# A two-step attention kernel: row sums taken from a column of ones in TensorE's products, normalised on GpSimd

## The chip, the cores and the metric

The kernel runs on one core of one Trainium2 chip. The metric is the device time of one execution in microseconds (us). A core has TensorE (PE: matmuls, transposes against an identity, and their weight loads, PEld), VectorE (DVE), ScalarE (ACT), GpSimd (POOL) and SyncE (SP, which issues the loads and stores here). They run side by side, each through its own instruction stream, and wait for one another on semaphores.

## The reference

The inputs are `x` (3327 x 128) and a sparse adjacency `adj` (3327 x 3327). `R` is `adj` plus the identity, divided by its row sums. Two steps are taken on two feature tables that both start as `x`:

```python
for n in range(STEPS):                              # STEPS = 2
    q, k = Xa @ W1.T @ W2.T, Xa @ W3.T
    probs = softmax(q @ k.T)                        # 3327 x 3327
    A = probs, a row's largest kept until 0.9 of its mass, the rest 0
    A = A / maximum(A.sum(-1, keepdims=True), 1e-12)
    Xf = R @ Xf
    Xa = A @ Xa
    Z = Z + Xf @ U1[n].T + Xa @ U2[n].T
```

The output is a layer norm of `x + Z` with gain and bias, added to `x` and normalised again. In the kernel the exponentials are not divided by the softmax's sum; a row's normalisation by the sum of what it keeps covers that.

## The kernel before

Rows are cut into 26 tiles of 128, and two tiles make a pair, so each step has 13 pairs (numbered 0 to 12 here). For a pair, TensorE forms the logits, ScalarE stores them in one of the buffers `E` and later takes their exponentials in place (`e_ready`). VectorE does the rest of the top-p choice:

- *Maxima:* MAX8 over runs of a row (line 748, 32 columns in step two) for the next pair, mixed into the search of the present one.
- *Search* (`search`, first instruction line 830): seven coarse trials of a threshold on 832 candidates, each two SCALAR_TENSOR_TENSOR with an accumulator (line 799) and three small instructions (lines 807 to 809); then finer trials, and a flag that the sequencer reads to branch. Rows that the search can't settle go through `level` first.
- *Mask* (`settle`): in step two four MATCH_REPLACE8 a tile take out ties (line 1122), and then one SCALAR_TENSOR_TENSOR over 128x3328 zeroes everything under the threshold in place (line 1124). Its accumulator gives the row's sum of kept exponentials, which a separate DVE_READ_ACCUMULATOR writes out; `a_ready` counts the tiles. After the pair's second tile VectorE waits for both, takes the maximum with `LEAST` (line 1152) and the reciprocal `a_inv` (line 1153).

TensorE works on *units*. An A unit (attention, one row tile) turns the masked tile in 26 transposes (line 530, `turn`), which ScalarE copies out (line 650), and multiplies the 26 blocks by the features (line 551, `multiply`). An R unit does the same with `adj`, whose rows SyncE loads into `S` and to whose diagonal GpSimd adds the identity (line 412). The order is written out: in step two a body per pair has its two A units and then four R units (pairs 0 to 4), three (5 to 11) or none (12). Products for step one use `X0`, which has a column of ones behind its 128 features, so that an R unit of step one yields its row sums as column 129. Step two's features are `YA` (attention) and `YF` (R units).

When a unit's products are done, ScalarE's `store_sums` copies them out of the accumulator's bank: in step one to `new_x` (line 669, or 667 for R units, unscaled, 129 columns), in step two to `part_h` (line 671), scaled by `a_inv` or `row_inv` a row. GpSimd's `add_part` then adds `part_h` to `H` (line 448) and counts `h_taken`; ScalarE's next copy but one waits for that. GpSimd does the units in their order, with the diagonal of the R unit after next in between. For an R unit of step one it has `save`: the inverse of the row sum by `inverse` (four one-element instructions a row, lines 423 to 426, each waited for through `then`), two scalings of 128x128 by it (lines 436 and 438) and an add (line 437).

After the last units VectorE takes layer norm statistics over three groups of tiles (line 1166), ScalarE takes square roots (line 708) and normalises (line 714), and VectorE applies gain and bias (lines 1190 and 1191). The statistics of the last two tiles wait for all adds of GpSimd.

Of the kernel before, what the change touches and what calls it, by code (L numbers as in the profile page):

```python
# [6 lines left out]
def gnn_top_p_kernel(nc, x, adj, W1, W2, W3, U1, U2, ln_g, ln_b, out):  # L7
# [6 lines left out]
    P = 128  # L14
# [172 lines left out]
    with ctx:  # L187
# [10 lines left out]
        YF = sb("YF", [P, NT, D])  # L198
        YA = sb("YA", [P, NT, D])
        H = sb("H", [P, NT, D])  # L200
# [15 lines left out]
        new_x = sb("new_x", [P, 2, D + 1])  # L216
        part_h = sb("part_h", [P, 2, D])
        scaled = sb("scaled", [P, D])
# [163 lines left out]
        def _(pool):  # L382
# [10 lines left out]
            pool.memset(above[:, 0:1], 0.0).then_inc(setup_done, 1)  # L393
            pool.memset(minus_one[:, :], -1.0).then_inc(setup_done, 1)
            pool.memset(carry[:, :, 0:1], 0.0).then_inc(setup_done, 1)
            pool.memset(carry[:, :, 1:8], 1.0).then_inc(setup_done, 1)
# [3 lines left out]
                      allow_small_or_imprecise_dtypes=True).then_inc(setup_done, 1)  # L400
            pool.wait_ge(setup_done, 13)
            pool.wait_ge(ident_ready, 1)
# [25 lines left out]
            def save(u):  # L428

                z = u.j % 2  # L430
                if u.kind == "R":
                    pool.wait_ge(sums_ready, u.k + 1)
                    d = row_inv[:, u.t:u.t + 1]
                    inverse(d, new_x[:, z, D:D + 1])
                    pool.wait_ge(out_emptied, u.j + 1)
                    then(pool.tensor_scalar(scaled[:, :], hy[:, z, 0:D], d, None, ALU.mult))
                    pool.tensor_tensor(H[:, u.t, :], scaled[:, :], H[:, u.t, :], ALU.add)
                    pool.tensor_scalar(YF[:, u.t, :], hy[:, z, D:2 * D], d, None, ALU.mult).then_inc(y_saved, 1)
                else:
                    pool.wait_ge(out_emptied, u.j + 1)  # L440
                    pool.tensor_tensor(H[:, u.t, :], hy[:, z, 0:D], H[:, u.t, :], ALU.add)
                    pool.tensor_copy(YA[:, u.t, :], hy[:, z, D:2 * D]).then_inc(y_saved, 1)

            def add_part(u):
                pool.wait_ge(sums_ready, u.k + 1)
                if u.m:
                    pool.wait_ge(h_taken, u.m)
                pool.tensor_tensor(H[:, u.t, :], part_h[:, u.m % 2, :], H[:, u.t, :], ALU.add).then_inc(h_taken, 1)  # L448

# [14 lines left out]
        def _(pe):  # L464
# [50 lines left out]
            last.then_inc(u_turned, 1)  # L515
            pe.wait_ge(setup_done, 13)

# [15 lines left out]
            def multiply(g):  # L533
                u, c, slot = seq_unit[g], seq_chunk[g], seq_slot[g]
                width = D + 1 if u.s == 0 and u.kind == "R" else D
                if u.s == 0:
# [51 lines left out]
        def _(act):  # L588
# [15 lines left out]

            act.wait_ge(setup_done, 13)
            for c in range(NCH):
# [45 lines left out]
            def store_sums(u):  # L652
# [6 lines left out]
                act.wait_ge(blk_used, u.end)  # L659
                if u.kind == "A":  # L660
                    gp = u.s * NPAIR + u.pair
                    act.wait_ge(inv_ready, gp + 1)
                    scale = a_inv[:, gp % 2, u.x:u.x + 1]
                elif u.s:
                    scale = row_inv[:, u.t:u.t + 1]
                if u.kind == "R" and u.s == 0:
                    ins = act.activation(new_x[:, u.j % 2, :], ps[:, 0:D + 1], ACT.Copy)
                elif u.turned:
                    ins = act.activation(new_x[:, u.j % 2, 0:D], ps[:, 0:D], ACT.Copy, scale=scale)
                else:  # L670
                    ins = act.activation(part_h[:, u.m % 2, :], ps[:, 0:D], ACT.Copy, scale=scale)  # L671
                ins.then_inc(sums_ready, 1)
# [53 lines left out]
        def _(dve):  # L726
# [92 lines left out]

            def search(link, s, par):  # L820
                n = NC[s]
# [10 lines left out]
                link.post(v.tensor_scalar(two(DROPZ), z, DROP, None, ALU.mult))  # L832
                link.post(v.tensor_scalar(two(LEAST), z, 1e-12, None, ALU.mult))
                link(v.tensor_tensor(two(BUDGET), csum[:, par, :], z, ALU.subtract))
# [226 lines left out]

            dve.wait_ge(setup_done, 13)
            dve.sem_clear(s_max)
# [13 lines left out]
            for s in range(STEPS):  # L1077
                runs.finish()
                for p in range(NPAIR):
# [9 lines left out]
                    link = Chain(s_search, runs, fill, 8 if s else 0)  # L1089
                    search(link, s, par)  # L1090

# [16 lines left out]
                    def settle():  # L1108
# [9 lines left out]
                        for xx in range(2):  # L1118
                            if s:
                                for k in range(MATCH):  # L1120
                                    back = e[:, xx, k * MW:(k + 1) * MW][:, ::-1]
                                    link.post(v.match_replace(back, gone[:, xx, k, :], back, 0.0))  # L1122
                                dve.wait_ge(s_tie, link.n)
                            v.scalar_tensor_tensor(out=e[:, xx, :], in0=e[:, xx, :], scalar=one(TSTAR, xx), in1=e[:, xx, :],  # L1124
                                                   op0=ALU.is_ge, op1=ALU.mult, accum_out=one(SUM, xx)).then_inc(a_ready, 1)

# [3 lines left out]
                    with dve.If(code > 0):  # L1130
# [13 lines left out]
                        else:  # L1144
                            by_tile()
                            settle()
                    link = Chain(s_tie)
                    if gp >= 2:
                        q = gp - 2
                        dve.wait_ge(sums_ready, a_unit[q // NPAIR, 2 * (q % NPAIR) + 1].k + 1)  # L1150
                    dve.wait_ge(a_ready, 2 * gp + 2)
                    link(v.tensor_tensor(two(SUM), two(SUM), two(LEAST), ALU.max))
                    v.reciprocal(a_inv[:, par, :], two(SUM)).then_inc(inv_ready, 1)

# [73 lines left out]
```

## Time and profile before

| | |
|---|---|
| median of 3 runs | 1553.54 us (1553.44 to 1553.98) |
| profiled execution | 1554.54 us, its span 1552.8 us |
| busy: VectorE | 1386.8 us, 89% of the span |
| busy: TensorE | 1222.1 us, 79%, weight loads 1035.3 us |
| busy: ScalarE | 893.1 us, 58% |
| busy: GpSimd | 197.2 us, 13% |
| step two, search of pair 0 to pair 12's last mask | 463.68 to 1501.27 us |

The span is the profiled execution from its first to its last instruction; what is left to its own time lies around the program. Engines wait for one another in turns, so a share of busy time says little by itself: the chain of work that ended last, followed back from the end, says which engine set the pace in which stretch. Busy time counts an instruction from its start to its end, and neighbours on VectorE overlap by their start and drain; the distance from one start to the next is what an instruction takes of the engine.

### The profile page before, as it was taken

Reading aid. Unit: us, or ns where it says so; the run is one execution under the profiler, and the core shown is the slowest. Engines: PE = TensorE matmul, PEld = TensorE weight load, DVE = VectorE, ACT = ScalarE, POOL = GpSimd, SP = SyncE. Lnnn points to the kernel's source line nnn. Section 1 sums busy time; section 2 is a strip of 40 time slices with the busy share of each in tenths; the row PEclk is TensorE's granted clock in tenths of the full one; section 3 lists DMA queues with packets and bytes.
Section 4 is the critical chain, followed back from the end, with each engine's and each line's share of the span. In section 5 each row is a group of like instructions: output and inputs, shape, how many; then the busy total and the mean of one; then the engine's idle time right before and its main releaser. Section 6 shows DMA issues by size and latency. Waiting matters only on the chain.

```text
span 1552.8 us, 29309 instructions
## 1 busy us (share of the span) xinstructions
PE 1222.1 (79%) x9162; PEld 1035.3 (67%) x9162; DVE 1386.8 (89%) x7148; ACT 893.1 (58%) x1737; POOL 197.2 (13%) x357
## 2 busy tenths in 40 slices
PE   8889999999989988979797949367844819276970
PEld 3767777777768968778787848366744718265970
DVE  4779999999859899889898989999998989899984
ACT  4688887887765566565555535334642525335435
POOL 0300000000103414142312010000000101000000
PEclk9999999999999989899899979779887959688985
DMA  5100000000023505041313221203030301203101
GB/s 188 46 2 1 2 2 2 2 2 2 23 112 102 190 20 177 26 153 46 133 45 133 89 89 46 89 1 133 21 113 2 133 0 51 84 1 133 46 1 44
DMA packets 16589, 96.41 MB, mean 62 GB/s; under 512 B 1251, under 2 KB 8930, under 8 KB 9730
## 3 DMA queue, kind: packets, MB, share of 16 engines
q1 hardware_dynamic: 16384, 94.14, 17.4%
q8 instruction: 72, 1.18, 0.3%
q14 instruction: 133, 1.09, 0.2%
HBM read 92.43 MB, written 1.70 MB: 61 GB/s over the span
## 4 chain that ended last, share of the span: by engine, by line
PE 46%; DVE 39%; ACT 7%; issue 5%; DVEq 1%; POOL 0%; DMA 0%; SPq 0%; ACTq 0%; POOLq 0%
PE bank L551 24%; PE bank L530 10%; DVE junkC L799 10%; DVE cand L748 9%; PE bank L491 8%; DVE E L1122 4%; ACT E L625 3%; DVE E L1124 2%; PE bank L566 2%; DVE sub L952 1%; DVE slots L851 1%; ACT blkT L650 1%; DVE junkS L799 1%; ACT H L714 1%; DVE st L808 1%
## 5 line engine op out<-in xcount | busy, mean ns | idle before, releaser
L650 ACT ACTIVATE blkT<-bank 128x512 f32<-128x512 f32 (+1 forms) x728 | 411.9, 566 | 445.9 <-PE bank L530 441.1
L748 DVE MAX8 cand<-E 128x8 f32<-128x32 f32 (+1 forms) x2992 | 391.0, 190 | 12.3 <-ACT E L602 11.7
L551 PEld LDWEIGHTS bank<-X,blkT 128*128 128x128 f32 x2704 | 330.5, 192 | 102.1 <-ACT blkT L650 64.9
L551 PE MATMUL bank<-X,blkT 128*128 128x128 f32 (+1 forms) x2704 | 376.0, 282 | 13.1 <-ACT blkT L650 10.5
L530 PE MATMUL bank<-ident,E 128*128 128x128 f32 x1144 | 187.9, 291 | 220.7 <-DVE E L1124 220.7
L530 PEld LDWEIGHTS bank<-ident,E 128*128 128x128 f32 x1144 | 147.5, 152 | 223.8 <-DVE E L1124 222.4
L799 DVE SCALAR_TENSOR_TENSOR junkC<-cand,st 128x128 f32<-128x128 f32 (+1 forms) x416 | 285.0, 722 | 4.2
L530 PE MATMUL bank<-ident,S 128*128 128x128 f32 x1560 | 240.3, 274 | 1.8 <-POOL S L412 1.8
L491 PE MATMUL bank<-kT,Q 64*128 64x512 f32 (+1 forms) x728 | 197.2, 615 | 7.5 <-ACT E L602 6.9
L551 PE MATMUL bank<-YA,blkT 128*128 128x128 f32 x1352 | 190.0, 285 | 8.4 <-ACT blkT L650 8.4
L602 ACT ACTIVATE E<-bank 128x512 f32<-128x512 f32 (+1 forms) x308 | 158.2, 567 | 63.5 <-PE bank L491 62.6
L530 PEld LDWEIGHTS bank<-ident,S 128*128 128x128 f32 x1560 | 185.1, 141 | 5.2 <-POOL S L412 2.4
L551 PEld LDWEIGHTS bank<-YF,blkT 128*128 128x128 f32 x1352 | 163.7, 192 | 34.1 <-ACT blkT L650 26.5
L551 PE MATMUL bank<-YF,blkT 128*128 128x128 f32 x1352 | 182.8, 279 | 0.0
L551 PEld LDWEIGHTS bank<-YA,blkT 128*128 128x128 f32 x1352 | 175.5, 202 | 8.6 <-issue 8.6
L1124 DVE SCALAR_TENSOR_TENSOR E<-E,st 128x3328 f32<-128x3328 f32 x44 | 161.6, 3687 | 8.8 <-DVE flag_i L929 6.7
L625 ACT ACTIVATE E<-E,negm 128x1664 f32<-128x1664 f32 x88 | 146.8, 1670 | 0.0
L448 POOL TENSOR_TENSOR H<-part_h,H 128x128 f32<-128x128 f32 x52 | 38.2, 735 | 663.4 <-ACT part_h L671 663.4
L1122 DVE MATCH_REPLACE8 E<-gone,E 128x832 f32<-128x832 f32 x104 | 103.8, 1008 | 0.0
L491 PEld LDWEIGHTS bank<-kT,Q 64*128 64x128 f32 x728 | 56.5, 186 | 42.4 <-issue 26.8
L620 ACT ACTIVATE cand<-cand,negm 128x128 f32<-128x128 f32 (+1 forms) x52 | 35.6, 687 | 49.3 <-DVE negm L767 49.3
L566 PE MATMUL bank<-UT,newT 128*128 128x256 f32 x104 | 34.1, 412 | 32.7 <-ACT newT L676 32.7
(200 smaller groups left out, 1139.5 us busy)
## 6 DMA issues: line engine op xcount, KB each, us to landing
S<-in_adj_dram SPq DMA_DIRECT2D x50, 1663.5 KB, 7.0
S<-in_adj_dram SPq DMA_DIRECT2D x2, 1455.6 KB, 8.6
X<-in_x_dram SPq DMA_DIRECT2D x6, 256.0 KB, 5.1
out_dram<-H SPq DMA_DIRECT2D x2, 768.0 KB
S<-in_adj_dram SPq DMA_DIRECT2D x2, 194.9 KB, 9.2
u_in<-in_L_gnn_U_dram SPq DMA_DIRECT2D x4, 64.0 KB, 10.4
w_in<-in_L_gnn_W_dram SPq DMA_DIRECT2D x2, 32.0 KB, 2.2
X<-in_x_dram SPq DMA_DIRECT2D x1, 64.0 KB
```

Of the source, the lines that this page charges most:

```text
L448: pool.tensor_tensor(H[:, u.t, :], part_h[:, u.m % 2, :], H[:, u.t, :], ALU.add).then_inc(h_taken, 1)
L491: pe.matmul(lg_banks(q)[xx][:, 0:LW[c]], Q[h0:h1, p, :], kT[h0:h1, s, c * BANK:c * BANK + LW[c]], start=True, stop=True).then_inc(logits_r ...
L530: m = pe.transpose(BLK[early][slot][:, b * P:(b + 1) * P], src[:, j * P:(j + 1) * P], ident[:, :])
L551: m = pe.matmul(bank[int(u.acc)][:, 0:width], blkT[:, slot, b * P:(b + 1) * P], rhs[:, j, 0:width], start=(j == 0), stop=(j == NT - 1))
L566: m = pe.matmul(TOUT[:, 0:2 * D], newT[:, :], UT[:, n:n + 2, :], start=True, stop=True)
L602: act.activation(E[where_e[s, p]][:, xx, c * BANK:c * BANK + LW[c]], lg_banks(q)[xx][:, 0:LW[c]], ACT.Copy).then_inc(logits_done, 1)
L625: return act.activation(e[:, xx, lo:hi], e[:, xx, lo:hi], ACT.Exp, bias=negm[:, par, xx:xx + 1], scale=1.0, accum_out=Zh[:, par, xx, half: ...
L650: act.activation(blkT[:, slot, 0:w], BLK[early][slot][:, 0:w], ACT.Copy).then_inc(blk_done, 1)
L748: v.max(cand[:, par, xx, 8 * r:8 * r + 8], E[where_e[self.s, self.p]][:, xx, r * w:min((r + 1) * w, N)]).then_inc(s_max, 1)
L799: return v.scalar_tensor_tensor(out=out, in0=a, scalar=limit, in1=a, op0=ALU.is_lt, op1=ALU.mult, accum_out=total)
L1122: link.post(v.match_replace(back, gone[:, xx, k, :], back, 0.0))
L1124: v.scalar_tensor_tensor(out=e[:, xx, :], in0=e[:, xx, :], scalar=one(TSTAR, xx), in1=e[:, xx, :], op0=ALU.is_ge, op1=ALU.mult, accum_out= ...
```

## The change

In step two the attention products carry the column of ones: `YA` gets a 129th column of ones, set once at the start, and an A unit of step two multiplies 129 columns. The mask keeps its shape but has no accumulator there. VectorE's wait for the masks, maximum and reciprocal are left out in step two; `least` becomes a tile of its own, by pair. ScalarE copies 129 columns unscaled, without waiting for an inverse. GpSimd's `add_part` does, for an A unit, the maximum with `least`, the inverse (`inverse`, four instructions) and the scaling of 128x128 ahead of its add. VectorE gets a wait, at the start of the search, for the adds of the pair before last, as `least` is written again there. Step one is as it was.

```diff
-        YA = sb("YA", [P, NT, D])
+        YA = sb("YA", [P, NT, D + 1])
...
-        part_h = sb("part_h", [P, 2, D])
+        part_h = sb("part_h", [P, 2, D + 1])
+        least = sb("least", [P, 2, 2])
+        sum_inv = sb("sum_inv", [P, 2])
...
+            pool.memset(YA[:, :, D:D + 1], 1.0).then_inc(setup_done, 1)
...
             def add_part(u):
                 pool.wait_ge(sums_ready, u.k + 1)
                 if u.m:
                     pool.wait_ge(h_taken, u.m)
-                pool.tensor_tensor(H[:, u.t, :], part_h[:, u.m % 2, :], H[:, u.t, :], ALU.add).then_inc(h_taken, 1)
+                ps = part_h[:, u.m % 2, 0:D]
+                if u.kind == "A":
+                    total, d = part_h[:, u.m % 2, D:D + 1], sum_inv[:, u.x:u.x + 1]
+                    then(pool.tensor_scalar(total, total, least[:, (NPAIR + u.pair) % 2, u.x:u.x + 1], None, ALU.max))
+                    inverse(d, total)
+                    then(pool.tensor_scalar(ps, ps, d, None, ALU.mult))
+                pool.tensor_tensor(H[:, u.t, :], ps, H[:, u.t, :], ALU.add).then_inc(h_taken, 1)
...
-                width = D + 1 if u.s == 0 and u.kind == "R" else D
+                width = D + 1 if (u.s == 0) == (u.kind == "R") else D
...
-                if u.kind == "A":
-                    gp = u.s * NPAIR + u.pair
-                    act.wait_ge(inv_ready, gp + 1)
-                    scale = a_inv[:, gp % 2, u.x:u.x + 1]
+                if u.kind == "A" and u.s == 0:
+                    act.wait_ge(inv_ready, u.pair + 1)
+                    scale = a_inv[:, u.pair % 2, u.x:u.x + 1]
...
+                elif u.kind == "A":
+                    ins = act.activation(part_h[:, u.m % 2, :], ps[:, 0:D + 1], ACT.Copy)
                 else:
-                    ins = act.activation(part_h[:, u.m % 2, :], ps[:, 0:D], ACT.Copy, scale=scale)
+                    ins = act.activation(part_h[:, u.m % 2, 0:D], ps[:, 0:D], ACT.Copy, scale=scale)
...
-                link.post(v.tensor_scalar(two(LEAST), z, 1e-12, None, ALU.mult))
+                if s and p >= 2:
+                    dve.wait_ge(h_taken, a_unit[s, 2 * (p - 2) + 1].m + 1)
+                link.post(v.tensor_scalar(least[:, par, :], z, 1e-12, None, ALU.mult))
...
-                            v.scalar_tensor_tensor(out=e[:, xx, :], in0=e[:, xx, :], scalar=one(TSTAR, xx), in1=e[:, xx, :],
-                                                   op0=ALU.is_ge, op1=ALU.mult, accum_out=one(SUM, xx)).then_inc(a_ready, 1)
+                            if s:
+                                v.scalar_tensor_tensor(out=e[:, xx, :], in0=e[:, xx, :], scalar=one(TSTAR, xx), in1=e[:, xx, :],
+                                                       op0=ALU.is_ge, op1=ALU.mult).then_inc(a_ready, 1)
+                            else:
+                                v.scalar_tensor_tensor(out=e[:, xx, :], in0=e[:, xx, :], scalar=one(TSTAR, xx), in1=e[:, xx, :],
+                                                       op0=ALU.is_ge, op1=ALU.mult, accum_out=one(SUM, xx)).then_inc(a_ready, 1)
...
-                    link = Chain(s_tie)
-                    if gp >= 2:
-                        q = gp - 2
-                        dve.wait_ge(sums_ready, a_unit[q // NPAIR, 2 * (q % NPAIR) + 1].k + 1)
-                    dve.wait_ge(a_ready, 2 * gp + 2)
-                    link(v.tensor_tensor(two(SUM), two(SUM), two(LEAST), ALU.max))
-                    v.reciprocal(a_inv[:, par, :], two(SUM)).then_inc(inv_ready, 1)
+                    if s == 0:
+                        link = Chain(s_tie)
+                        if gp >= 2:
+                            dve.wait_ge(sums_ready, a_unit[s, 2 * (p - 2) + 1].k + 1)
+                        dve.wait_ge(a_ready, 2 * gp + 2)
+                        link(v.tensor_tensor(two(SUM), two(SUM), least[:, par, :], ALU.max))
+                        v.reciprocal(a_inv[:, par, :], two(SUM)).then_inc(inv_ready, 1)
```

## Rows read from the trace of the kernel before

**Rows 1.** The chain that ended last, whole span: start us, us, what.

```profile
759.93 2.25 PE bank L551 x20
...
838.56 6.67 ACT E L625 x8
846.14 2.11 DVE junkC L799 x4
...
1489.88 3.70 DVE E L1124 x2
1493.63 2.82 PE bank L530 x12
```

**Rows 2.** Busy time by engine and granted clock, one stretch of step two.

```profile
core 0: us, PE busy (x) PEld busy (x) DVE busy (x) ACT busy (x) POOL busy (x), PEclk, DMA share, GB/s
845.00:1494.00 649.00, 428.02 (x3384) 383.98 (x3385) 610.35 (x3213) 286.15 (x512) 41.84 (x65) 0.83 0.18 62
```

**Rows 3.** Timeline of VectorE, 925 to 942 us: start us, us, instruction.

```profile
933.48 3.69 DVE L1124 SCALAR_TENSOR_TENSOR E<-E,st 128x3328 f32<-128x3328 f32 x1
937.09 0.08 DVE L1124 DVE_READ_ACCUMULATOR E<-E,st 128x1 f32 x1
937.28 0.16 DVE L1152 TENSOR_TENSOR st<-st 128x2 f32<-128x2 f32 x1
...
937.69 0.16 DVE L830 TENSOR_TENSOR st<-Zh 128x2 f32<-128x2 f32 x1
```

**Rows 4.** Timeline of VectorE and GpSimd, 941 to 955 us.

```profile
942.09 0.52 POOL L448 TENSOR_TENSOR H<-part_h,H 128x128 f32<-128x128 f32 x1 [33.45 <-ACT part_h L671]
...
942.23 1.27 DVE L799 SCALAR_TENSOR_TENSOR junkC<-cand,st 128x832 f32<-128x832 f32 x1
...
943.54 0.16 DVE L807 TENSOR_TENSOR st<-st 128x2 f32<-128x2 f32 x1
...
944.14 1.08 DVE L799 SCALAR_TENSOR_TENSOR junkC<-cand,st 128x832 f32<-128x832 f32 x1
945.15 0.08 DVE L799 DVE_READ_ACCUMULATOR junkC<-cand,st 128x1 f32 x1
```

**Rows 5.** Timeline of VectorE and GpSimd, three places where GpSimd saves R units.

```profile
475.07 0.57 POOL L423 TENSOR_TENSOR row_inv<-new_x,minus_one 128x1 f32<-128x1 f32 x1 [24.09 <-ACT new_x L667]
...
475.39 1.08 DVE L799 SCALAR_TENSOR_TENSOR junkC<-cand,st 128x832 f32<-128x832 f32 x1
...
477.61 0.19 POOL L426 TENSOR_TENSOR row_inv<-row_inv,slack 128x1 f32<-128x1 f32 x1
...
553.11 1.27 POOL L436 TENSOR_SCALAR scaled<-hy,row_inv 128x128 f32<-128x128 f32 x1 [9.08 <-ACT hy L686]
...
553.94 0.20 DVE L807 TENSOR_TENSOR st<-st 128x2 f32<-128x2 f32 x1
...
554.63 1.17 DVE L799 SCALAR_TENSOR_TENSOR junkC<-cand,st 128x832 f32<-128x832 f32 x1
...
593.21 0.60 POOL L438 TENSOR_SCALAR YF<-hy,row_inv 128x128 f32<-128x128 f32 x1
```

**Rows 6.** Groups by shape: count, busy us, mean ns, idle before.

```profile
L551 PE MATMUL bank<-YA,blkT 128*128 128x128 f32 x1352 | 190.0, 285 | 8.4 <-ACT blkT L650 8.4
L551 PE MATMUL bank<-X,blkT 128*128 128x129 f32 x1352 | 185.5, 279 | 3.9 <-ACT blkT L650 3.9
...
L671 ACT ACTIVATE part_h<-bank,a_inv 128x128 f32<-128x128 f32 x26 | 9.5, 367 | 2.1 <-PE bank L551 1.9 <-issue 0.2
...
L667 ACT ACTIVATE new_x<-bank 128x129 f32<-128x129 f32 x26 | 7.3, 279 | 8.9 <-PE bank L551 8.7
...
L1160 DVE TENSOR_TENSOR X<-X,gb 128x3328 f32<-128x3328 f32 x1 | 3.6, 3627 | 0.0
```

**Rows 7.** Timeline: GpSimd and TensorE at pair 0's diagonal, GpSimd and VectorE at the end.

```profile
573.02 1.23 POOL L412 TENSOR_TENSOR S<-S,ident 128x128 f32<-128x128 f32 x1
...
583.82 0.60 PE L530 MATMUL bank<-ident,S 128*128 128x128 f32 x4
...
1513.53 0.45 POOL L448 TENSOR_TENSOR H<-part_h,H 128x128 f32<-128x128 f32 x1 [7.32 <-ACT part_h L671]
...
1520.23 1.76 DVE L1190 TENSOR_TENSOR H<-H,gb 128x1536 f32<-128x1536 f32 x1 [3.05 <-ACT H L714]
```

More of the change, by code:

```diff
@@ L400, in _ @@
                       allow_small_or_imprecise_dtypes=True).then_inc(setup_done, 1)
-            pool.wait_ge(setup_done, 13)
+            pool.wait_ge(setup_done, 14)
             pool.wait_ge(ident_ready, 1)
@@ L441, in save @@
                     pool.tensor_tensor(H[:, u.t, :], hy[:, z, 0:D], H[:, u.t, :], ALU.add)
-                    pool.tensor_copy(YA[:, u.t, :], hy[:, z, D:2 * D]).then_inc(y_saved, 1)
+                    pool.tensor_copy(YA[:, u.t, 0:D], hy[:, z, D:2 * D]).then_inc(y_saved, 1)
             def add_part(u):
@@ L515, in _ @@
             last.then_inc(u_turned, 1)
-            pe.wait_ge(setup_done, 13)
+            pe.wait_ge(setup_done, 14)
             def turn(g, early):
@@ L603, in store_logits @@
                                    ACT.Copy).then_inc(logits_done, 1)
-            act.wait_ge(setup_done, 13)
+            act.wait_ge(setup_done, 14)
             for c in range(NCH):
@@ L818, in smallest_kept, with search @@
                 return w, d
-            def search(link, s, par):
+            def search(link, s, p, par):
                 n = NC[s]
@@ L1059, in drop_ties @@
                 link(v.memset(excess[:, xx, :], 0.0))
-            dve.wait_ge(setup_done, 13)
+            dve.wait_ge(setup_done, 14)
             dve.sem_clear(s_max)
@@ L1089, in _ @@
                     link = Chain(s_search, runs, fill, 8 if s else 0)
-                    search(link, s, par)
+                    search(link, s, p, par)
                     if p + 1 < NPAIR:
```

## The prediction

> **What bounds the kernel now.** I read the chain of work that ended last first, then the timeline around one mask of step two, then the same stretch with GpSimd beside VectorE, and last the groups by shape for the durations of what is new.
>
> Step two has two stages with different limits. Up to 845 us the chain runs over TensorE and ScalarE; the reader is to see that it enters pair 5's search from ScalarE's exponentials at 838.56. From 846.14 to the last first-tile mask at 1489.88 every row of the chain is VectorE's, and only at 1493.63 does TensorE take over for the last two units [rows 1]. In that stretch VectorE is busy 610 of 649 us and TensorE 428 [rows 2]. So a microsecond taken from VectorE between 846 and 1490 counts in full, and one taken before 845 counts nothing. Pairs are numbered 0 to 12; the searches of pairs 5 to 12 lie in the VectorE stretch, and with them the first-tile masks of pairs 5 to 12 (8) and the second-tile masks of pairs 5 to 11 (7). Pair 12's second mask is not on the chain: TensorE is still multiplying the first tile.
>
> **What VectorE loses in work.** [Rows 3] show the end of pair 5. The second mask starts at 933.48, its accumulator read at 937.09; then come the maximum (937.28), the reciprocal and, at 937.69, the first instruction of the next search. The maximum waits for the mask to end; the next search's first instruction waits only for exponentials that were done long before.
>
> *The accumulator read.* The mask takes 3.61 us from its start to that of its read (937.09 less 933.48); the trial on 832 elements takes 1.01 (945.15 less 944.14) [rows 3, 4]. The difference, 2.60 us over 2496 elements, is 1.04 ns an element; 832 of them are 0.87 us, so main instruction and read have 0.14 us fixed between them. I give the read half, 0.07 us; its own row of 0.08 bounds it above, nothing below (a read wholly under the next instruction).
>
> *The tail of a pair.* With the two small instructions gone, nothing makes the sequencer wait for the mask, so the next search's first instruction can be queued behind it: its start moves from 937.69 to 937.09 less 0.07, that is 0.67 us. The lower bound is 0.41 (937.69 less 937.28, the two small instructions alone), if the queue does not run ahead over the branches.
>
> Sum on VectorE: 8 first masks by 0.07 are 0.56, 7 second masks by 0.67 are 4.69, together 5.25 us. In the lower case it is 7 by 0.41, 2.87 us.
>
> **What GpSimd gains in work, and what that costs VectorE.** Each of the 26 attention units of step two gets a maximum, four instructions of the inverse and a scaling of 128x128, each waited for, ahead of the add. Nobody waits for the sums in that stretch: the next unit's partial sums need the add of two units before, and the new wait of VectorE, early in a search, is for the adds of two pairs before. What the chain of waits cannot hide is that GpSimd's work delays VectorE's while both run.
>
> [Rows 4] show it for the add as it is now: it starts at 942.09, and the trial beside it takes 1.27 us where the next one takes 1.08, so 0.19. For the new instructions I take the saves of step one's R units, which use the same helper. The one-element power takes 0.57 us at 475.07, and the trial that starts inside it at 475.39 takes its usual 1.08: nothing. (The other one-element ones take 0.19, as at 477.61, and a scaling that waits for nobody 0.60, as at 593.21.) The scaling of 128x128 issued at 553.11 waits out a trial (1.27 us) and then lies beside the three small instructions: from 553.94 to the next trial at 554.63 is 0.69, where undisturbed it is 0.60 (943.54 to 944.14): 0.09 [rows 4, 5]. So I take 0.10 us a unit, the 0.01 for the five one-element instructions. In the VectorE stretch lie the units of pairs 4 to 11, 16 of them, all beside trials as the one at 942.09 (each would wait out several, some 6 us a unit): 16 by 0.10 are 1.6 us. Bounds: nothing, if the scalings fall beside other work; and 0.19 more for each unit, what the add costs, 3.0 us.
>
> The Trainium skill (SBUF — State Buffer, section "Who interferes with whom") says that a VectorE instruction with two SBUF inputs contends with a GpSimd instruction that reads SBUF, and that the second to issue blocks until the first has finished. The rows agree that GpSimd waits out the trial, but not that VectorE waits out all of a GpSimd instruction: the power cost it nothing. By the rule's letter the sum is that of the second rival.
>
> **The other parts.** *TensorE:* the attention products of step two have 129 columns instead of 128. Of 20 matmuls in 2.25 us [rows 1] one has 0.113 us, a column at most 0.9 ns; on TensorE's part of the chain (pairs 0 to 4 and the last pair, 12 units of 26) that is at most 0.28 us. Below, nothing: step one's products of 129 columns have a mean of 279 ns and step two's of 128 columns one of 285 [rows 6]. I take 0.15.
> *ScalarE:* the copy of the sums loses its per-row scale. The unscaled copy of 129 columns takes 279 ns, the scaled one of 128 takes 367 [rows 6]. Only the last one lies on the chain, ahead of the square roots: 0.09 us less. Its dropped wait for the inverse was over long before.
> *VectorE's new wait* is satisfied a pair earlier; between nothing and 0.05 us a pair, I take 0.1 us in all.
> *The tail:* the last unit's add starts at 1513.53 and would now come after six instructions: one-element ones of 0.2 to 0.3 with their gaps, the power's 0.57, the scaling's 0.6, some 2.5 us. The final statistics behind it have 3.05 us of idle VectorE before 1520.23 [rows 7], so they cost nothing; without that cover all 2.5 would count.
> *The diagonal* queued behind the second unit's sums on GpSimd starts at 573.02 now; TensorE turns that block at 583.82 [rows 7]. A chain of 6 us fits in the 9.6 between its end and that. The extra memset runs in the first microseconds, under the first loads.
>
> **Sum.** 5.25 + 0.09 - 1.6 - 0.15 - 0.1 = 3.5 us. The profiled execution took 1554.54, a microsecond over the median of the runs, 1553.54; a difference carries over: 1551.0 against the profiled one, **1550.0 against the median**. 0.2% (3.1 us) is about what a measurement here tells from no change; the forecast lies just beyond it.
>
> **Rivals.**
> *The gain is given back on GpSimd, or the queue does not run ahead.* With the add's 0.19 more for each unit the loss is 3.0 + 1.6 and the time 1553.0; with VectorE's lower 2.87 us in place of 5.25 and everything else as above the gain is 1.1 us, the time 1552.4. For it: trials of two inputs fill the very stretch in which the sums arrive. Against: the scaling's measured 0.09 and the branch instructions that already run under the mask. Chance 0.27.
> *VectorE is held for whole GpSimd instructions* (the other side). One unit's new instructions take 0.57 + 0.6 + 4 by 0.19, some 1.9 us; if VectorE stood for all of it, 16 by 1.9 are 30 us and the time is 1553.5 - 5.3 + 30, 1578. It decides from 0.33 us a unit on (5.25 over 16). The row at 475.39 speaks against it; a scaling and an add that both hit at the worst could reach it in part. Chance 0.08.
> *The mask runs faster without its accumulator.* At twice the rate a mask is 1.73 us shorter (half of 3328 by 1.04 ns), 15 of them 26 us: 1524. The addition of 128x3328 at the end, two inputs and no accumulator, takes 3627 ns [rows 6], the same rate, so chance 0.03. The Trainium skill (Vector Engine (DVE) Microarchitecture Reference, section "Points that are easy to get wrong") says that this kind of instruction with two sources that are not bf16 runs at half throughput, both read ports taken and none left for the accumulator; the addition's row disagrees that the accumulator is what costs.
> *As forecast*, 2.3 to 4.8 us less: 0.50. *Contention next to nothing*, 5 to 6 us less, 1548.2: 0.12.
>
> **How the numbers follow.** Faster by over 0.2%: the better part of the forecast (0.40 of 0.50), 0.12 and 0.03, together 0.55. Within 0.2%: the rest of the forecast and nearly all of the first rival, 0.37. Slower: 0.08. The range leaves out the doubled rate and the held VectorE: low 1547.8 (all of 5.3 with a little from phase), high 1553.0 (the first rival's worse end). The forecast's own range is 1548.7 to 1551.2.
>
> **What would show it.** The mask's accumulator reads gone in step two; the next search's first instruction at about 3.54 us after the second mask's start instead of 4.21; the stretch from pair 5's search to pair 12's first mask shorter by some 3.6 us; scalings beside trials, with the small instructions or trials lengthened by about 0.1. Pairs 0 to 4 should end as they do. It would be wrong if the trials were lengthened by more than 0.3 us a unit, or if the first instruction of a search still started after the mask's end with a gap of its own.

## The result and the profile after

The median of 14 runs is 1550.15 us (1548.76 to 1551.95), beside 1553.33 us (1552.37 to 1553.98) in 14 runs of the kernel before: a ratio of 0.9981 with a 95% interval of 0.9973 to 0.9989, so 1.7 to 4.2 us less. The interval leaves out no change, but the gain is no larger than the 1.6 and 3.2 us over which the single runs of the two kernels spread. The profiled execution took 1550.85 us, its span is 1548.8.

The chain that ended last, of the kernel after (start us, us, what), answers to [rows 1]:

```profile
758.94 2.25 PE bank L561 x20
...
837.57 6.67 ACT E L635 x8
845.16 2.11 DVE junkC L810 x4
...
1485.10 3.70 DVE E L1138
1488.84 2.82 PE bank L540 x12
```

The reader is to see the same two stages. Pair 5's search is entered from ScalarE, 0.98 us earlier than before (845.16 against 846.14, both at the first trial), and the last first-tile mask starts 4.78 us earlier (1485.10 against 1489.88). So some 3.8 us were gained in the VectorE stretch, and a microsecond was there ahead of it. That microsecond can't be put down to the change: it is there from VectorE's first instruction on (11.34 us after, 12.49 before), and in the two repeats below pair 5's search starts 0.3 and 2.2 us earlier than before.

The window of that stretch (same columns as [rows 2]), of the kernel after:

```profile
845.00:1494.00 649.00, 437.94 (x3410) 393.88 (x3411) 612.04 (x3187) 286.02 (x513) 100.48 (x161) 0.82 0.18 62
```

GpSimd's busy time has grown from 42 to 100 us, VectorE is as full as it was, and more of TensorE's work fits in the same window as everything comes earlier.

The end of pair 5 on VectorE and the first add behind it on GpSimd, of the kernel after (start us, us, instruction), answers to [rows 3, 4]:

```profile
931.82 3.68 DVE L1138 SCALAR_TENSOR_TENSOR E<-E,st 128x3328 f32<-128x3328 f32 x1
935.42 0.15 DVE L841 TENSOR_TENSOR st<-Zh 128x2 f32<-128x2 f32 x1
...
941.27 0.59 POOL L426 TENSOR_TENSOR sum_inv<-part_h,minus_one 128x1 f32<-128x1 f32 x1
...
941.67 1.08 DVE L810 SCALAR_TENSOR_TENSOR junkC<-cand,st 128x832 f32<-128x832 f32 x1
941.94 0.86 POOL L427 TENSOR_TENSOR slack<-part_h,sum_inv 128x1 f32<-128x1 f32 x1
...
943.99 0.17 DVE L819 TENSOR_SCALAR st<-st 128x2 f32<-128x2 f32 x1
944.18 0.63 POOL L457 TENSOR_SCALAR part_h<-part_h,sum_inv 128x128 f32<-128x128 f32 x1
944.20 0.18 DVE L820 TENSOR_TENSOR st<-st 128x2 f32<-128x2 f32 x1
944.41 1.08 DVE L810 SCALAR_TENSOR_TENSOR junkC<-cand,st 128x832 f32<-128x832 f32 x1
944.90 0.91 POOL L458 TENSOR_TENSOR H<-part_h,H 128x128 f32<-128x128 f32 x1
...
945.42 1.27 DVE L810 SCALAR_TENSOR_TENSOR junkC<-cand,st 128x832 f32<-128x832 f32 x1
```

Read it twice. First the tail of a pair: the next search's first instruction starts 3.60 us after the second mask's start (935.42 less 931.82); before it was 4.21. Then the neighbours: the one-element instructions wait out a trial and cost it nothing (1.08 us), the scaling starts beside the last of the three small instructions and lengthens that one, at 944.20, by 0.02, and only the add costs the trial beside it 0.19 (1.27 against 1.08), as it did before. The scaling starts beside the last small instruction in the same way in 15 of the stretch's 16 units; the other one lies behind the coarse trials. The Trainium skill (SBUF — State Buffer, section "Who interferes with whom") has a VectorE instruction with two SBUF inputs and a GpSimd instruction that reads SBUF block one another for whole instructions. GpSimd's side agrees: the add takes 0.91 us here and 0.45 where nothing is beside it [rows 7]. VectorE's side does not: the add lies beside the trial for 0.39 us (945.42 to 945.81), the trial loses 0.19 of them, and the measurement decides.

Groups by shape (count, busy us, mean ns, idle before), answering to [rows 6]:

```profile
L561 PE MATMUL bank<-YA,blkT 128*128 128x129 f32 x1352 | 193.9, 288 | 8.4 <-ACT blkT L660 8.4
L1138 DVE SCALAR_TENSOR_TENSOR E<-E,st 128x3328 f32<-128x3328 f32 x26 | 96.0, 3691 | 0.9
```

A column more is 3 ns on a mean of 285, but these means mix stretches at both levels of TensorE's granted clock; on the chain 20 of the matmuls take 2.25 us as before [rows 1]. The mask without an accumulator runs at the rate of the mask with one: in step one, where it is kept, the 3328-element mask has a mean of 3682. The end of the span (timeline, all engines), answering to [rows 7]:

```profile
1508.48 0.28 ACT L680 ACTIVATE part_h<-bank 128x129 f32<-128x129 f32 x1 [1.91 <-PE bank L561]
...
1511.45 0.45 POOL L458 TENSOR_TENSOR H<-part_h,H 128x128 f32<-128x128 f32 x1
...
1511.93 0.49 DVE L1183 BATCH_NORM_STATS2 stat<-H 128x6 f32<-128x128 f32 x2 [0.81 <-POOL H L458]
...
1515.54 1.76 DVE L1207 TENSOR_TENSOR H<-H,gb 128x1536 f32<-128x1536 f32 x1 [2.12 <-ACT H L725]
...
1542.12 1.14 SPq L380 DMA_DIRECT2D out_dram<-H  x1
```

The statistics now wait 0.81 us for GpSimd's last add, and VectorE still has 2.12 us of idle time behind them (3.05 before), so GpSimd's six late instructions cost nothing. The last row is new: the final store's issue takes 1.14 us. The kernel before has this:

```profile
1546.80 0.45 SPq L378 DMA_DIRECT2D out_dram<-H  x1
```

One more thing moved in the last stretch. TensorE has stood idle for 8 to 9 us when it starts on the last two units. It starts them at the lower level of its granted clock (0.50, 1.2 GHz) and goes on at the upper one (1.00, 2.4 GHz) from 7.6 us after the start of the last first-tile mask before, and from 7.9 us after the change (8.8 and 8.5 in the two repeats). The products end 0.2 us later for it (0.6 and 0.4). In all eleven profiles of kernels with the 129th column this rise comes later than in the three of kernels without (7.9 to 9.5 us against 6.8 to 7.6). But it also differs by 0.8 us between profiles of the kernel after, and no run here changes it on purpose, so that the change causes it is not shown.

Four measures serve the experiments. *Stretch*: from the first instruction of pair 5's search to pair 12's first mask. *Distance*: from a second mask's start to the next search's first instruction. *Trials*: the seven coarse trials, from the search's first instruction to the one behind them, summed over pairs 5 to 12. *Store*: the issue of the last store. All in us, each from one profile:

| kernel | stretch | distance | trials | store |
|---|---|---|---|---|
| before | 644.53 | 4.21 | 163.49 | 0.45 |
| after | 640.74 | 3.60 | 163.10 | 1.14 |
| after, two repeats (e0, e11) | 639.97, 640.16 | 3.60 | 163.45, 163.10 | 1.13 |
| after, accumulator kept (e1, e12) | 642.70, 643.77 | 3.61 | 164.48, 165.04 | 1.13, 1.12 |
| after, with the wait (e2) | 643.25 | 3.92 | 164.01 | 1.12 |
| after, sums unscaled (e3) | 640.15 | 3.60 | 163.21 | 1.12 |
| before, GpSimd's work added (e4) | 645.39 | 4.21 | 163.70 | 0.45 |
| after, scaled twice (e5) | 642.55 | 3.60 | 164.79 | 1.13 |
| after, `YA` last (e9) | 640.14 | 3.60 | 163.09 | 0.45 |

### The profile page after: what moved, and what is told of

Its sections match the earlier page's. It is cut to its first block, busy times and chain, and to the rows that moved or that the text cites. A ratio compares the mean times of both kernels' runs of the same rounds, so it can differ in the third digit from the quotient of the medians.

```text
span 1548.8 us, 29386 instructions
## 1 busy us (share of the span) xinstructions
PE 1227.5 (79%) x9162; PEld 1040.5 (67%) x9162; DVE 1382.3 (89%) x7096; ACT 891.6 (58%) x1737; POOL 287.6 (19%) x514
## 3 DMA queue, kind: packets, MB, share of 16 engines
q8 instruction: 72, 1.18, 0.3%
## 4 chain that ended last, share of the span: by engine, by line
PE 47%; DVE 39%; ACT 7%; issue 5%; DVEq 1%; POOL 0%; DMA 0%; SPq 0%; ACTq 0%; POOLq 0%
PE bank L561 24%; PE bank L540 11%; DVE junkC L810 10%; DVE cand L759 9%; PE bank L501 8%; DVE E L1135 4%; ACT E L635 3%; DVE E L1138 2%; PE bank L576 2%; DVE sub L965 2%; DVE slots L864 1%; ACT blkT L660 1%; DVE junkS L810 1%; ACT H L725 1%; DVE st L819 1%
## 5 line engine op out<-in xcount | busy, mean ns | idle before, releaser
L561 PE MATMUL bank<-YA,blkT 128*128 128x129 f32 x1352 | 193.9, 288 | 8.4 <-ACT blkT L660 8.4
L561 PEld LDWEIGHTS bank<-YA,blkT 128*128 128x128 f32 x1352 | 179.3, 205 | 8.6 <-issue 8.6
L455 POOL TENSOR_SCALAR part_h<-part_h,least 128x1 f32<-128x1 f32 x26 | 15.3, 587 | 395.9 <-ACT part_h L680 395.9
L444 POOL TENSOR_TENSOR H<-hy,H 128x128 f32<-128x128 f32 x26 | 15.1, 580 | 339.5 <-ACT hy L697 339.5
```

Source lines behind the costliest of these rows:

```text
L561: m = pe.matmul(bank[int(u.acc)][:, 0:width], blkT[:, slot, b * P:(b + 1) * P], rhs[:, j, 0:width], start=(j == 0), stop=(j == NT - 1))
```

## The experiments

**The kernel after, again.** No edit: one run with a profile, and ten more beside the kernel before.

> The changed kernel once more, unaltered, for a second profile. The stretch looked at in all of these runs is the one that VectorE sets alone: from the first instruction of pair 5's search to the start of pair 12's first mask, 644.53 us before and 640.74 after the change. If the profile's stretches repeat, this one lies within 0.3 us of 640.74, and differences of half a microsecond between kernels can be read from it; if not, they can't.

> The changed kernel again, to be timed beside the others of this call: 0.9981 of before by its first timing, within 0.0008.

1550.88 us in the single run; in the ten 1549.67 us, ratio 0.9978 (0.9968 to 0.9987), beside 1553.79 for the kernel before. The distance repeats to a hundredth; the stretch varies over 0.8 us between profiles of one program, more than was expected. Differences of a stretch below that prove nothing alone.

**The wait alone.** VectorE's wait for the masks at a pair's end is put back, without the two small instructions.

```diff
+                    else:
+                        dve.wait_ge(a_ready, 2 * gp + 2)
```

> The changed kernel with the wait for both masks put back at a pair's end in step two, without the maximum and the reciprocal. From the second mask's start to the next search's first instruction it was 4.21 us before and 3.60 after. If the two small instructions alone were the gain (the prediction's lower case, 0.41 us), the distance is about 3.80. If most of it is that the queue can't run ahead over the wait, it is about 4.0 or more. By either the stretch grows by 7 times what the distance grows.

1553.46 us, ratio 0.9999 (0.999 to 1.0009): the whole gain is gone. The second mask of one pair and what follows it, VectorE's timeline:

```profile
1024.93 3.68 DVE L1138 SCALAR_TENSOR_TENSOR E<-E,st 128x3328 f32<-128x3328 f32 x1
1028.85 0.16 DVE L841 TENSOR_TENSOR st<-Zh 128x2 f32<-128x2 f32 x1 [0.24 <-DVE E L1138]
1029.05 0.17 DVE L843 TENSOR_SCALAR st<-st 128x2 f32<-128x2 f32 x1
```

The distance is 3.92 us, 0.32 of the 0.61 back, with a gap of its own (0.24) that the mask ends: without the wait the next instruction is queued while the mask runs. That settles the split: 0.32 for the wait, 0.29 for the two instructions and the accumulator read. The Trainium skill (VectorE: DVE Perf Modes, section "The DRAIN you can't avoid") reports a chain of copies that took as long with a semaphore after each as without; here a wait on the engine's own long instruction costs 0.32 us, and the measurement decides. The time went up by more than 7 times 0.32 (2.2 us): the trials of four searches are also some 0.24 longer each (20.65 against 20.42). One of their units, VectorE and GpSimd:

```profile
1106.90 0.16 DVE L818 TENSOR_TENSOR st<-st 128x2 f32<-128x2 f32 x1
1107.00 0.63 POOL L457 TENSOR_SCALAR part_h<-part_h,sum_inv 128x128 f32<-128x128 f32 x1
1107.10 0.30 DVE L819 TENSOR_SCALAR st<-st 128x2 f32<-128x2 f32 x1
...
1107.62 1.08 DVE L810 SCALAR_TENSOR_TENSOR junkC<-cand,st 128x832 f32<-128x832 f32 x1
```

Here the scaling starts beside the first small instruction, not the last. The second one takes 0.30 us in place of 0.17, and the next trial comes 0.72 us behind the first one's start instead of 0.61: some 0.12 us a unit, in eight units of these four searches. So a small shift in VectorE's timing changes what the same work on GpSimd costs it. Four units of one repeat of the kernel after (e0) land like this too.

**The accumulator alone.** Kept in step two's masks, though nobody uses its sum; run twice.

```diff
-                        op0=ALU.is_ge, op1=ALU.mult)
+                        op0=ALU.is_ge, op1=ALU.mult, accum_out=one(SUM, xx))
```

> The changed kernel with the accumulator put back on step two's masks (its sum goes unused). The prediction's price, 0.07 us for an accumulator read, expects 15 masks on the chain to take 15 by 0.07, 1.05 us, more: a stretch of 641.8. The rival, that the read lies under the start of the next instruction (in the profile after the change the second tile's replacement starts 3.60 us after the mask, against 3.61), expects 0.15 us: 640.9, and a start-to-start distance of 3.61.

> The changed kernel with the accumulator put back on step two's masks, once more. Its first profile had the reads at 0.01 us each but one stall of 1.4 us at the start of pair 12's search, and its time lay 2 us above the changed kernel's. If that stall belongs to this program (its instructions lie otherwise in memory), it is there again and the time is again 1 to 2 us above the changed kernel's in the same call. If it was chance, it is gone, and the time is within 0.5 us of the changed kernel's.

1552.83 us, ratio 0.9996 (0.9986 to 1.0006), and 1553.59 us, 1.0001 (0.9992 to 1.001): keeping it costs some 2 to 4 us against the kernel after. Pair 11's second mask and the search behind it, with the accumulator kept:

```profile
1437.80 3.69 DVE L1138 SCALAR_TENSOR_TENSOR E<-E,st 128x3328 f32<-128x3328 f32 x1
1441.41 0.08 DVE L1138 DVE_READ_ACCUMULATOR E<-E,st 128x1 f32 x1
1441.41 0.16 DVE L841 TENSOR_TENSOR st<-Zh 128x2 f32<-128x2 f32 x1
1443.01 0.17 DVE L843 TENSOR_SCALAR st<-st 128x2 f32<-128x2 f32 x1 [1.45 <-issue]
```

The same place in the kernel after:

```profile
1438.04 3.69 DVE L1138 SCALAR_TENSOR_TENSOR E<-E,st 128x3328 f32<-128x3328 f32 x1
1441.64 0.15 DVE L841 TENSOR_TENSOR st<-Zh 128x2 f32<-128x2 f32 x1
1441.83 0.17 DVE L843 TENSOR_SCALAR st<-st 128x2 f32<-128x2 f32 x1
```

The read itself costs 0.01 us (3.61 against 3.60): its row of 0.08 lies under the next instruction, which starts at the same stamp. All 15 reads are 0.15 us. What costs is elsewhere: the third and fourth rows are 1.60 us apart where the kernel after has 0.19, with no wait in between ("issue"). This stall of 1.4 us is at the same place in both profiles of this program and in none of the kernel after or before, so it belongs to the program, not to the read as an operation. Summed over the stretch, VectorE's pauses of over 0.2 us make 17.0 us in the kernel before, in the kernel after and in both of its repeats, and 19.0 and 19.1 us in the two profiles with the accumulator kept: the stall is 1.4 of those 2 us, and the rest lies in other pauses, behind branches. With 15 reads by 0.01 that covers the 1.96 us of e1's longer stretch; e12 has some 0.6 more in longer trials. Why the pauses moved is not shown. One candidate, which no run tests, is the loading of code: from 0.2 us before this search's start to 3 us behind it the instruction queue (q14) moves two pieces of 8 KB in both profiles with the stall, and one in the kernel after.

**GpSimd's work taken out.** Maximum, inverse and scaling are left out of the kernel after.

```diff
-                if u.kind == "A":
-                    ...
-                    inverse(d, total)
-                    then(pool.tensor_scalar(ps, ps, d, None, ALU.mult))
```

> The changed kernel without GpSimd's six new instructions (the sums of step two's attention units are added without being normalised: that part is left out). VectorE's work is the same. The prediction's price of 0.10 us for each of 16 units expects the stretch 1.6 us shorter, 639.1. The rival, that the scaling takes over most of the delay that the add had caused (search lengths grew by 0.55 us in all after the change), expects 0.5 us: 640.2.

1550.17 us, ratio 0.9977 (0.9968 to 0.9987): not to be told from the kernel after. The trials do not fall either (163.21). Search by search, pairs 6 to 12 sum to 142.75 without this work and 142.98 with it: 0.02 us for each of their 14 units (0.04 in the repeat e0, where four units land beside the first small instruction).

**GpSimd's work added.** To the kernel before, on a spare tile ahead of each attention unit's add; and to the kernel after, a second scaling.

```diff
+                if u.kind == "A":
+                    total, d = spare[:, D:D + 1], spare[:, D + 1:D + 2]
+                    then(pool.tensor_scalar(total, total, spare[:, D + 2:D + 3], None, ALU.max))
+                    inverse(d, total)
+                    then(pool.tensor_scalar(spare[:, 0:D], spare[:, 0:D], d, None, ALU.mult))
```

> The kernel before, with GpSimd doing the change's six new instructions for each attention unit of step two on a tile of its own, ahead of the add; nothing else is changed. The prediction's price of 0.10 us a unit expects 1.6 us more than before (ratio 1.001) and the coarse trials of pairs 5 to 12 (first instruction of a search to the one behind the seventh trial, 163.49 us in all before) longer by as much. The rival, that a waiting GpSimd slips its scaling in beside small instructions and only its add delays VectorE, as before, expects the same time within 0.5 us and the trials within 0.5 us of 163.49.

```diff
+                    then(pool.tensor_scalar(spare[:, :], ps, d, None, ALU.mult))
```

> The changed kernel with every scaling of 128x128 done once more into a tile that nobody reads. By the prediction's price the trials of pairs 5 to 12 (163.10 and 163.45 us in two profiles after the change) grow by 16 by 0.10, 1.6 us; by the rival they stay within 0.5 us, and so does the time.

The first: 1556.18 us, ratio 1.0014 (1.0005 to 1.0023), beside 1554.0. Its trials of pairs 6 to 12 are 143.60, 0.66 more than before's 142.94, 0.05 a unit on average: five units, whose scaling starts beside the first small instruction, cost 0.12 each, the others next to nothing. The stretch is 0.86 us longer in all, about as much as it varies between profiles of one program; the rest of the 2.2 us stays open. The second: 1552.09 us, 0.9987 (0.9975 to 1.0). Its profile has the scalings of one unit like this:

```profile
944.18 0.63 POOL L458 TENSOR_SCALAR spare<-part_h,sum_inv 128x128 f32<-128x128 f32 x1
...
944.91 1.06 POOL L459 TENSOR_SCALAR part_h<-part_h,sum_inv 128x128 f32<-128x128 f32 x1
...
945.42 1.18 DVE L812 SCALAR_TENSOR_TENSOR junkC<-cand,st 128x832 f32<-128x832 f32 x1
946.05 0.87 POOL L460 TENSOR_TENSOR H<-part_h,H 128x128 f32<-128x128 f32 x1
...
946.65 0.29 DVE L820 TENSOR_TENSOR st<-st 128x2 f32<-128x2 f32 x1
```

The first scaling has the shelter of the small instructions, the second waits out a trial and lengthens the one behind it by 0.10 (1.18), and the add then lengthens a small instruction by 0.13 instead of a trial by 0.19. Over pairs 6 to 12 the trials take 144.63, 1.65 more than in the kernel after: 0.12 a unit. So a scaling does cost what the prediction took from [rows 5] where it waits out a trial or starts beside the first small instruction; in the kernel after it does neither.

**R units moved.** In both kernels four R units are moved from the early pairs to later ones, so that VectorE sets the pace in pairs 1 to 4 too, and four more tails of a pair count.

```diff
-    STEP_R = [4] * 5 + [3] * 7 + [0]
+    STEP_R = [3, 3, 3, 3, 4, 4, 3, 4, 4, 4, 3, 3, 0]
```

> The changed kernel with four R units moved from the bodies of pairs 0 to 3 (three instead of four) to those of pairs 5, 7, 8 and 9 (four instead of three), where TensorE stands idle behind long searches. If TensorE's and ScalarE's work sets the pace up to pair 5, as the prediction reads the chain, four periods of some 73.5 us fall to what VectorE needs, 57.8 for the search, 7.7 between the masks and 3.6 to the next search, 69.1: 17 us less, some 1533, with about 1 us lost to adds beside the later trials. If it is VectorE that sets it there too, or if the moved units come late in the later bodies, there is no gain: 1550.

> The same four R units moved in the kernel before: periods of 57.8 + 7.7 + 4.2, 69.7 us, four of them 15 us less than now, some 1538. By the reading that a shorter tail counts where VectorE sets the pace and nowhere else, the gap to the changed kernel with the same move is then 11 second masks by 0.61 us, 6.7 us, instead of 7 by 0.61. If the tail's gain has another cause, the gap stays at 3 to 4 us.

After: 1536.64 us, ratio 0.9885 (0.987 to 0.99). Before: 1540.04 us, 0.9908 (0.9894 to 0.9921), both beside 1554.0. The early searches, 73 to 74 us apart from pair 1 on in the original order, come 69 to 70.5 (after) and 70 us (before) apart: TensorE's order did set that stage. The gain is 14 to 15 us in each kernel, where 17 and 15 were expected. But the change is worth only 3.4 us here, no more than in the old order; from pair 1's search to pair 12's first mask the two profiles differ by 4.93 us, where 11 tails by 0.61 make 6.7; and behind that mask the kernel after takes 1.56 us longer to the end of the span, half of it in the last store, half in the later rise of TensorE's clock. Around pair 2's second mask, the kernel after with the order moved:

```profile
684.78 3.68 DVE L1138 SCALAR_TENSOR_TENSOR E<-E,st 128x3328 f32<-128x3328 f32 x1
685.29 3.49 POOL L440 TENSOR_TENSOR H<-scaled,H 128x128 f32<-128x128 f32 x1
688.38 0.42 DVE L841 TENSOR_TENSOR st<-Zh 128x2 f32<-128x2 f32 x1
688.76 0.60 POOL L441 TENSOR_SCALAR YF<-hy,row_inv 128x128 f32<-128x128 f32 x1
688.83 0.31 DVE L843 TENSOR_SCALAR st<-st 128x2 f32<-128x2 f32 x1
...
690.18 1.09 DVE L810 SCALAR_TENSOR_TENSOR junkC<-cand,st 128x832 f32<-128x832 f32 x1 [0.64 <-DVE st L849]
```

The kernel before with the order moved:

```profile
686.75 3.49 POOL L437 TENSOR_TENSOR H<-scaled,H 128x128 f32<-128x128 f32 x1
...
690.22 0.60 POOL L438 TENSOR_SCALAR YF<-hy,row_inv 128x128 f32<-128x128 f32 x1
...
690.50 0.16 DVE L830 TENSOR_TENSOR st<-Zh 128x2 f32<-128x2 f32 x1
...
691.30 1.08 DVE L799 SCALAR_TENSOR_TENSOR junkC<-cand,st 128x832 f32<-128x832 f32 x1
```

In both an add of GpSimd waits out the mask (3.49 us) and a scaling follows. Before, it follows beside the pair's two small instructions, and the first trial starts 0.80 us after the search's first instruction; after, that instruction starts right behind the mask and meets the add's end and the scaling, and the first trial comes after 1.80 us. Of this microsecond GpSimd costs 0.40: the searches of pairs 4 and 5 begin beside the same work, and their first trial comes after 1.20 us. The other 0.6 are the pause of 0.64 in the last row, with nothing on GpSimd beside it; the same search has a pause of 0.46 us with `YA` last in the same order (e10, below), and its cause is not shown. Three searches by 0.40 and this pause are 1.8 us, which leaves 4.9 of the 6.7.

**`YA` allocated last.** In the kernel after `H` lies behind the longer `YA`, 104 bytes (26 by 4) further on in each partition. Here `YA` is allocated behind all else, and `H` lies a whole 13,312 bytes (26 by 128 by 4) ahead of its old place; alone, and with the R units moved.

```diff
-        YA = sb("YA", [P, NT, D + 1])
...
+        YA = sb("YA", [P, NT, D + 1])
```

> The changed kernel with the tile YA laid out behind all others, so that the tiles that followed it lie where they did relative to a KB again; no instruction is changed. In every profile of a kernel with the longer YA the last store's issue takes 1.12 to 1.14 us, in every one without it 0.45. If the place of the stored tile H is what costs, the issue takes 0.45 us again and the end comes 0.7 us earlier. If it has another cause, it stays at 1.13.

> The changed kernel with YA laid out last and the four R units moved as in the earlier run (1536.64 us there, 0.9885 of before). If the two gains add, 0.7 us less than that: 0.988 of before. If not, 0.9885.

Alone: 1549.93 us, ratio 0.9974 (0.9965 to 0.9983). Its last store, timeline:

```profile
1542.32 0.45 SPq L380 DMA_DIRECT2D out_dram<-H  x1
```

From that issue's start to the end of the span it is 5.98 us, in the kernel after 6.68 (1548.8 less 1542.12), before 6.00. So the layout makes the 0.7 us, by the place of `H`, which this store reads; the three stores of `H` ahead of it take 7.07 us together in both kernels. By time alone this is too small to tell from 0.9978. Both edits together: **1535.28 us, ratio 0.9886 (0.9871 to 0.9901)** beside 1553.79, 14 us under the kernel after. That is the moved order, not to be told from it alone (0.9885): the store's issue is back at 0.45 us here too, but four runs don't show 0.7 us.

## Why the prediction came out where it did

The time of 1550.15 us is within 0.2 us of the forecast, but the sum got there with terms that were off in both directions. That they about cancel is luck; the gain on VectorE and its reason were foreseen.

*The tail of a pair:* 0.61 us, forecast 0.67; seven give 4.27, not 4.69. The reason given for it held: the next search's first instruction is queued under the mask, and putting back the wait alone restores the gap. The bound of 0.41, a queue that does not run ahead, is out.

*The accumulator read:* mis-sized. 0.07 was half of a fixed 0.14 us that was split without a reason; the read takes 0.01 from start to start. The eight first masks give 0.08 in place of 0.56. VectorE's gain is 4.35 us, not 5.25.

*Contention on GpSimd:* mis-sized for this kernel. Forecast 0.10 us a unit, 1.6 in all; measured 0.02 a unit against the kernel without that work, and the trials as a whole are no longer than before. The step that failed is where the scaling lands. The row it was priced from [rows 5] has it beside all three small instructions, and there the price holds: 0.12 a unit in the profile with the wait, and as much with a second scaling. In the kernel after, the inverse's waits on GpSimd bring the scaling to the last small instruction, where little is left to lengthen. This error is of the other sign than those on VectorE and at the end, and about cancels them.

*The end:* one step was missed. The longer `YA` moved `H`, and the last store's issue grew by 0.69 us on the very last stretch; the prediction looked at the columns of `YA`, not at what lies behind it. The later rise of TensorE's clock in the last two units, 0.2 to 0.6 us in the three profiles of this kernel, had no term either.

*The rest:* ScalarE's unscaled copy, the 129th column, the new wait, GpSimd's tail under VectorE's idle time and the unchanged early pairs came out as small as forecast. The last copy takes 0.28 us as said, a search's first trial still starts 0.8 us behind its first instruction, the new wait between them, and early searches keep their pace (pair 1 to pair 5 in 294.5 us after, 294.3 before).

The new sum: 4.27 (tails) + 0.08 (reads) + 0.08 (copy) - 0.32 (16 units by 0.02) - 0.69 (store) = 3.4 us, and 2.8 to 3.2 with the clock's later rise taken off, of a measured 1.7 to 4.2. Of the rivals, the mask at twice the rate is out by its duration, VectorE held for whole GpSimd instructions by the trials. The gain given back on GpSimd did not happen here, though the experiments with more of its work show that it can. "Contention next to nothing" came nearest to what happened on GpSimd; that its 5 to 6 us were not reached is due to the read, the tail and the end.

## What to carry to other kernels

An engine's wait on its own long instruction can cost as much as the instructions behind it (0.32 us against 0.29 here): look for the gap between a long instruction's end and the next start, and move whatever needs its result to an engine with time to spare. A row's duration is not its price: measure from start to start, with and without it. And work on a neighbour engine is priced by where it lands, so a chain that happens to land in the gaps is cheap only in that order: the same scaling cost 0.02 or 0.12 us, by which of three neighbours it met first.

## What the runs showed beyond that

- The issue of one store grew from 0.45 to 1.12 to 1.14 us when its source tile lay 104 bytes further on in each partition, in every profile with that layout, and went back to 0.45 when the tile was shifted by 13,312 bytes from its old place instead. The other stores of that tile did not grow. Why is not shown.
- A program can have a stall of 1.4 us on VectorE at one fixed place with no wait in it: keeping an accumulator whose read costs 0.01 us made a kernel some 2 to 4 us slower. A difference of that size between two variants is no proof of the price of the operation that was edited.
- A GpSimd add of 128x128 beside a long VectorE instruction waits out nearly all of it (3.49 us beside a mask, 0.45 alone), and what follows on GpSimd then hits what follows on VectorE.
